# ScalarE takes the keys out of PSUM in step 0, in place of VectorE

### What does this kernel compute?

```python
def proj(x, w, b):
    y = jnp.einsum('bsd,ed->bse', x, w) + b
    return y.reshape(B, -1, H, D_K).transpose(0, 2, 1, 3)
qh = proj(layernorm(x), w_q, b_q)
kh = proj(ctx_1024, w_k, b_k)          # 77 keys per batch
vh = proj(ctx_1024, w_v, b_v)
attn = softmax(einsum('bhqd,bhkd->bhqk', qh, kh) / sqrt(D_K))
x = x + einsum('bsd,ed->bse', attn @ vh, w_o) + b_o
...                                    # then x + experts(layernorm(x))
```

### Which lines change?

The keys of every batch but the first are taken out of PSUM by ScalarE, with `activation` and the function Identity, between `split_probs` and `norm` of step 0. It waits until VectorE's copy of the values has been counted on `kv_full`. The first batch's keys stay on VectorE.

```diff
 (ScalarE)
+            def full_k(j):
+
+                after(act, kv_full, j.value(KC + 1, 1))
+                after(act, k_part, j.value(2))
+                for m in range(KC):
+                    act.activation(k_full[:, m, :], ps_a[:, m * KS:(m + 1) * KS], ACT.Identity,
+                                   bias=bk32[:, m:m + 1]).then_inc(kv_full, 1)
...
-                extra = {0: [(a and not second, lambda _: norm(a, 0, xin, xn, xt_turned, 1, xn_ready, m)),
+                extra = {0: [(a and not first, lambda _: full_k(a)),
+                             (a and not second, lambda _: norm(a, 0, xin, xn, xt_turned, 1, xn_ready, m)),
                              (first, lambda _: split_x(a)), (first, lambda _: spread_half())],
 (VectorE)
             def full_k(j):
 
-                if is_first(j):
-                    dve.wait_ge(k_first, 1)
-                after(dve, k_part, j.value(2))
+                dve.wait_ge(k_first, 1)
                 for m in range(KC):
                     dve.tensor_scalar(k_full[:, m, :], ps_a[:, m * KS:(m + 1) * KS], bk32[:, m:m + 1], None,
                                       ALU.add).then_inc(kv_full, 1)
 
             def full_kv(j):
                 after(dve, kv_made, j.value(1, 1))
-                if not is_first(j):
-                    full_k(j)
                 after(dve, v_part, j.value(2))
                 dve.tensor_tensor(v_full[:], ps_v(j), bv32[:], ALU.add).then_inc(kv_full, 1)
```

### What does the profiler show before the change?

One profiled execution on the slowest core, in us unless ns is written; L12 is line 12 of the kernel. 1 busy time (PEld: TensorE's weight loads), 2 busy tenths in 40 slices (PEclk: granted clock), 3 DMA queues, 4 the chain that ended last, 5 costly groups with the idle time before them and its releaser, 6 DMA issues.

```text
span 888.4 us, 31885 instructions
## 1 busy us (share of the span) xinstructions
PE 835.9 (94%) x11936; PEld 765.6 (86%) x11936; DVE 606.1 (68%) x1932; ACT 478.2 (54%) x900; POOL 298.5 (34%) x427
## 2 busy tenths in 40 slices
PE   4999899999999988899999999999999999999995
PEld 2777777778778777899999999999999999999994
DVE  7789888888898877585575566457556657445452
ACT  5777787888888876353353344335334435323231
POOL 4799444434444345422112221222112221122212
PEclk9999999999999999999999999999999999999998
DMA  6311222222322364783373247236435622222221
GB/s 212 94 46 45 86 90 80 67 84 69 96 74 79 110 153 119 178 186 76 60 152 63 27 106 132 36 60 123 80 60 89 125 52 37 36 37 31 30 36 18
DMA packets 109875, 74.03 MB, mean 83 GB/s; under 512 B 66444, under 2 KB 99802, under 8 KB 109818
## 3 DMA queue, kind: packets, MB, share of 16 engines
q1 hardware_dynamic: 83898, 36.09, 16.8%
q0 software_dynamic: 13536, 19.85, 12.7%
q10 hardware_dynamic: 12384, 17.35, 8.2%
HBM read 36.27 MB, written 26.80 MB: 71 GB/s over the span
## 4 chain that ended last, share of the span: by engine, by line
PE 73%; POOL 7%; issue 5%; ACT 4%; DVE 4%; DMA 4%; SPq 1%; ACTq 0%; POOLq 0%; DVEq 0%
PE bank L564 16%; PE bank L566 16%; PE bank L565 16%; PE bank L759 6%; PE bank L760 6%; PE bank L761 6%; PE bank L633 3%; DMA expert_rows<-rows,slot_u 2%; POOL e_stage L1572 2%; PE bank L640 2%; POOL e_lo L1580 2%; ACT xn L913 1%; ACT pt_hi L878 1%; POOL e_hi L1576 1%; DMA cx<-in_ctx_t 1%
## 5 line engine op out<-in xcount | busy, mean ns | idle before, releaser
L564 PE MATMUL bank<-xg,e_hi 128*128 128x128 f16 x2176 | 372.8, 220 | 2.5 <-DVE xg L1407 2.5
L566 PE MATMUL bank<-xg,e_lo 128*128 128x128 f16 x2176 | 372.8, 220 | 0.0
L565 PE MATMUL bank<-xg,e_hi 128*128 128x128 f16 x2176 | 372.8, 220 | 0.0
L1665 POOL DMA_INDIRECT out<-y_sb,tok_row x67 | 107.7, 1608 | 417.4 <-DVE y_sb L1427 392.8
L564 PEld LDWEIGHTS bank<-xg,e_hi 128*128 128x128 f16 x2176 | 213.0, 98 | 4.9 <-issue 2.2
L565 PEld LDWEIGHTS bank<-xg,e_hi 128*128 128x128 f16 x2176 | 213.0, 98 | 1.4
L566 PEld LDWEIGHTS bank<-xg,e_lo 128*128 128x128 f16 x2176 | 213.0, 98 | 0.0
L942 ACT ACTIVATE g_act<-bank 128x512 f32<-128x512 f32 x136 | 81.1, 597 | 216.6 <-PE bank L566 209.6
L1432 DVE SCALAR_TENSOR_TENSOR h_full<-bank,g_act 128x512 f32<-128x512 f32 x136 | 94.0, 692 | 113.1 <-ACT g_act L942 107.0
L759 PE MATMUL bank<-e_hi,h_hi 128*128 128x256 f16 x544 | 148.4, 273 | 3.6 <-DVE h_lo L1438 3.0
L761 PE MATMUL bank<-e_hi,h_lo 128*128 128x256 f16 x544 | 148.4, 273 | 0.0
(11 more groups left out here) (184 smaller groups left out, 1667.7 us busy)
## 6 DMA issues: line engine op xcount, KB each, us to landing
e_stage<-in_gate_w ACTq DMA_DIRECT2D x24, 256.0 KB
e_stage<-in_up_w ACTq DMA_DIRECT2D x22, 256.0 KB
e_stage<-in_down_w ACTq DMA_DIRECT2D x20, 256.0 KB
expert_rows<-pads SPq DMA_DIRECT2D x8, 530.0 KB
xin<-in_x SPq DMA_DIRECT2D x16, 256.0 KB, 2.8
xres<-in_x SPq DMA_DIRECT2D x16, 256.0 KB
out<-x SPq DMA_DIRECT2D x16, 256.0 KB, 2.2
k_diag<-k_parts SPq DMA_DIRECT2D x124, 9.6 KB
```

Of the source, the lines that this page charges most:

```text
L564: pe.matmul(dst, a_hi(c), b_hi(c), start=c == 0, stop=False)
L565: pe.matmul(dst, a_hi(c), b_lo(c), start=False, stop=False)
L566: mm = pe.matmul(dst, a_lo(c), b_hi(c), start=False, stop=ends and c == chunks - 1)
L1665: pool.indirect_dma_start(out, bass.IndirectOffsetOnAxis(tok_from[:], 0), y_from[:], None, compute_op=ALU.add).then_inc(added, 16)
```

### How fast was the old version?

| what | value |
|---|---|
| time, median of 3 | 893.14 us |
| the profiled execution's own time | 890.38 us |
| span of the profiled execution | 888.4 us |
| mean granted TensorE clock | 0.991 |
| busy in the span: PE, DVE, ACT, POOL | 94%, 68%, 54%, 34% |
| 60 to 290 us (230 us): PE, DVE, ACT, POOL busy | 214.36, 202.62, 187.20, 114.80 us |
| 290 to 888 us (598 us): PE, DVE, ACT, POOL busy | 578.33, 356.61, 250.93, 142.49 us |

### Did it help?

The edit cost 0.57% of the run time.

The changed kernel takes 898.54 us, the median of 10 runs (894.80 to 899.67), against 893.16 us for the kernel before in 10 runs (890.63 to 894.33). The ratio is 1.0057, with a 95% interval of 1.0042 to 1.0072: slower by 5.4 us, or between 3.8 and 6.4 us by the interval.

What follows compares the result with a forecast made beforehand. It took a chain through ScalarE, from pt_hi over xn to TensorE's turn, as the bound: 14 x 0.42 = 5.9 us, less 0.4 us, on 893.1 gives 898.6 us, range 895.0 to 901.6.

Steps and rivals of the forecast that it cites:

- The chain through ScalarE: Step 0: ScalarE takes pt_hi, then makes two xn, and TensorE turns xn; this path sets the end where the change acts.
- its price: Two added 128x77 activations between pt_hi and xn on ScalarE, estimated at 0.42 us for the pair.
- the count of rounds: Of 16 batches, the first keeps its copy and the second has xn made earlier: 14 delays, 5.9 us.
- that the delay reaches the round through TensorE's turn of `xn`: TensorE idles for xn before its turn in 10 rounds; matrix work follows in order, so delaying xn delays the round.
- that VectorE's next reduction waits for scores: VectorE's next reduction waits for scores TensorE finishes at about the same moment, so about 0.41 us a round brings nothing.
- ScalarE would not stand idle for VectorE's values: Before the key copies on ScalarE: values would be done at about 193.73 us, before pt_hi ends at 194.37.
- VectorE's saved time lies beside the path: VectorE loses about 0.41 us of work a round, but the turn of xn does not hang on it.
- the opposite case: VectorE, 88% busy, paces the rounds: 14 x 0.41 us come off, 887.4 us; chance of faster by over 0.2%: 0.08.
- the keys would reach GpSimd about 0.6 us later: Keys reach GpSimd about 0.6 us later, with some slack before the next round's scores need them.
- that correction: 0.4 us taken off the 5.9 us total, as waits later in the rounds may take up a little.

Runs made afterwards that it cites:

- the spare pair: Against the kernel before: two more 128x77 activations into an unread buffer, on ScalarE where the changed kernel takes the keys; 897.44 us, ratio 1.0052.

### Why was the prediction right?

It gave 898.6 us with a range of 895.0 to 901.6, and 898.54 us was measured. The chain through ScalarE, its price and the count of rounds were as it described. Two of its steps did not hold: that the delay reaches the round through TensorE's turn of `xn`, and that VectorE's next reduction waits for scores. Neither shows in the number.

The main cause of the slowdown is that the two key copies on ScalarE lengthen, by about 0.42 us in every steady round, a run of ScalarE instructions without idle time between them: `pt_hi`, the two `xn`, `pt_lo`, `probs`, `pt_hi`, and `xt_hi`, which takes the turned input out of PSUM. VectorE's `xt_lo` and then TensorE's projection of the queries follow `xt_hi` at once. That projection starts 4.13 us after the first `pt_hi` before the change and 4.55 us after it, and the period of a round went from 18.92 to 19.33 us. Fourteen such rounds make 5.7 us, where 5.4 us were measured.

- It said that the end is set by a chain through ScalarE from `pt_hi` over the two `xn`. That held: two unneeded copies of the same size on ScalarE ahead of `xn`, with TensorE's turn waiting for them too and everything else as it was, took the kernel from 892.63 to 897.44 us.
- It said that TensorE's turn of `xn` comes next in the chain, and that the matrix work behind the turn carries the delay on. This link failed. With the keys taken behind `xn`, with the change as it is, and with the spare pair, the turn came 0.33, 0.41 and 0.53 us late, but the query projection 0.42, 0.42 and 0.43 us, and the round grew by 0.42 to 0.43 us each time. TensorE's weight load for the projection stood idle for `xt_lo` even before the change (0.22 us). In the changed kernel the two added copies delay the turn and `xt_hi` by nearly the same amount, so the right number is no evidence for this link.
- It priced the pair of copies at 0.42 us, from 0.82 us for a pair with 256 columns and 0.21 us for one instruction with 16. The pair moves `xn` by 0.42 us, and lasts 0.52 us from start to end. A part of an instruction's record overlaps the next one, so the move in the start times is what counts.
- It said that ScalarE would not stand idle for VectorE's values. That held in the round near 195 us: the values are done at 195.90 us, ScalarE is free at 196.55. The chain of waits still names them, since it follows the semaphore.
- It said that VectorE's saved time lies beside the path. That held: with the keys taken by ScalarE in an idle gap earlier in the same step, VectorE is relieved just as much, and the round takes 18.89 us against 18.92. VectorE's idle time in front of `xt_lo` is 1.14 us there, where it had been 0.72. The reason that it gave did not hold, though: the next reduction, `row_max`, did not wait for scores but started 0.41 us earlier, as did, within some hundredths, all that VectorE does up to `xt_lo`. The wait that took up the saving is the one for `xt_hi`. The busy share of 88% that made the opposite case look strong did not show that VectorE was the limit.
- It said that the keys would reach GpSimd about 0.6 us later, and that this would be absorbed. That held: GpSimd starts on them 0.65 us later (1.24 us after `pt_hi` against 0.59), and with the keys taken behind `xn` they are 0.99 us later still, and the kernel took 897.27 us, no more than the changed one.
- It counted 14 rounds and took off 0.4 us for waits later in the rounds. No such recovery shows in the steady rounds, which lose the full 0.4 us each; 5.4 us lies inside the interval of 3.8 to 6.4 us, so that correction is neither borne out nor refuted.

One thing it left out: ahead of the turn TensorE waits for `xn` and also for the bank of the keys, which the turn overwrites. With `xn` taken first and the keys second, TensorE waited for the keys instead (0.55 us). That order took 897.27 us against 892.63. But this wait is not what it cost, since the turn was then only 0.33 us late: the keys still lay ahead of `xt_hi` in ScalarE's run and moved it by 0.41 us.

The Trainium skill, in "PSUM — Partial Sum Buffer", section "Engine vs sequencer instructions", says that ScalarE's queue is strictly first in, first out. The traces agree: the pair put in front of `xn` moves it, and each ScalarE instruction up to `xt_hi`, by 0.41 to 0.42 us. The Trainium skill, in "Perfetto Trace Analysis", section "Optimizing Scalar/DVE Operations", says that moving work from a saturated VectorE to ScalarE may make sense. Here VectorE was 88% busy and the move brought nothing measurable even in ScalarE's gap, the best of the three places tried: 894.25 us against 892.63 with an interval that includes no change.

What stays open: the kernel with the keys in the gap lies 1.6 us above the kernel before by the medians, but the interval of its ratio, 0.9992 to 1.0031, includes no difference, and its steady rounds show none. Whether anything outside the steady rounds costs a little stays open. So does whether the turn would set the round if it were delayed alone and by more: no run delays it without `xt_hi`.

### What carries over to other kernels?

Moving work to a less busy engine is priced by what stands behind it in that engine's queue, not by the two busy shares. Look for a run of instructions without idle time between them that ends in something the bounding engine waits for. Work put anywhere into that run can cost its full length each round, here 0.42 us in front of `xn` and 0.42 us behind it. The same work put into a gap that the queue already has cost nothing here.

The first wait that the profile names on the bounding engine need not be the one that counts. If two points downstream are delayed, compare runs in which they are delayed by different amounts, and see which of them the period follows.

### What did the runs show of the hardware?

- In the changed kernel an activation of 128x77 from PSUM with a bias has a record of 0.314 us and moves the next one by about 0.21 us (0.42 us for a pair). Two key copies take about the same time on ScalarE as on VectorE (0.52 and 0.49 us from start to end), so ScalarE shows no advantage for tiles of this size.
- The early rounds, in which the first expert's weights are also loaded, are uneven. The round that starts near 79 us took 21.19 us before, 19.93 us in the changed kernel and 22.08 us with the spare pair, where most steady rounds of a kernel agree within a few hundredths of a microsecond. TensorE's wait for the spread keys' DMA there was 2.1 us before, 2.4 us with the spare pair, and not seen in the changed kernel. The three rounds from `xn` near 40 us on took 58.31 to 61.69 us in the profiled executions of the five kernels, a spread of 3.4 us beside an effect of 5 us, so the period of the steady rounds is the better measure.
